# Rows moved by one token in two DMAs, other orders at the joints of a feed-forward block, and one bank for sums and maxima in differential attention

**Profiler page.** One profiled execution on the slowest core, in us unless ns is written; L12 is line 12 of the kernel. 1 busy time (PEld: TensorE's weight loads), 2 busy tenths in 40 slices (PEclk: granted clock), 3 DMA queues, 4 the chain that ended last, 5 costly groups with the idle time before them and its releaser, 6 DMA issues. The chain is left out here.

```text
span 3062.7 us, 59855 instructions
## 1 busy us (share of the span) xinstructions
PE 2432.3 (79%) x20642; PEld 1547.4 (51%) x20734; DVE 2066.7 (67%) x3483; ACT 1554.0 (51%) x2600; POOL 927.3 (30%) x1361
## 2 busy tenths in 40 slices
PE   3599999999957978858779879558888888866667
PEld 1466666666634845637547548322332333344554
DVE  4588888888868668658697486465666565645444
ACT  1466666666635545438555355214444444543443
POOL 1434434434246134200181261112222222212220
PEclk7699999999979999979899899767787778788999
DMA  8566666666412011000120120141111111100000
GB/s 205 128 142 142 144 143 143 142 144 145 119 53 62 8 42 33 9 4 1 44 69 6 26 51 7 52 151 43 31 42 42 40 33 42 37 10 9 9 9 22
DMA packets 248946, 197.74 MB, mean 65 GB/s; under 512 B 60916, under 2 KB 214024, under 8 KB 246504
## 3 DMA queue, kind: packets, MB, share of 16 engines
q1 hardware_dynamic: 248264, 194.80, 25.6%
q10 hardware_dynamic: 544, 1.08, 0.2%
HBM read 114.79 MB, written 62.01 MB: 58 GB/s over the span
## 5 line engine op out<-in xcount | busy, mean ns | idle before, releaser
L2636 ACT ACTIVATE dh_probT<-dh_tt 128x1024 f32<-128x1024 f32 x288 | 291.4, 1028 | 368.8 <-PE dh_tt L2408 368.8
L772 DVE TENSOR_REDUCE ah_negmax<-ah_scores 128x1 f32<-128x1024 f32 x256 | 313.5, 1224 | 8.8
L2569 DVE TENSOR_REDUCE dh_tile_max<-dh_sa 128x8 f32<-128x1024 f32 x192 | 234.7, 1222 | 111.2 <-PE dh_sa L2373 110.7
L817 ACT ACTIVATE ah_prob<-ah_scores,ah_negmax 128x1024 f32<-128x1024 f32 x256 | 284.3, 1110 | 19.0 <-DVE ah_negmax L772 14.2
L669 PE MATMUL ah_turned<-ident_s,ah_prob 128*128 128x128 f32 x2048 | 276.0, 278 | 7.9 <-DVE ah_probT L757 7.4
L801 ACT ACTIVATE ah_probT<-ah_turned 128x512 f32<-128x512 f32 x256 | 153.5, 599 | 236.5 <-PE ah_turned L669 236.4
L847 POOL TENSOR_TENSOR ah_far<-ah_masks,ah_raw 128x512 f32<-128x512 f32 x128 | 134.1, 1048 | 418.2 <-ACT ah_raw L807 413.4
L669 PEld LDWEIGHTS ah_turned<-ident_s,ah_prob 128*128 128x128 f32 x2048 | 234.6, 147 | 22.1 <-issue 15.9
L2437 PE MATMUL dh_outp<-dh_probT,dh_v 128*32 128x512 f32 (+3 forms) x1536 | 234.9, 656 | 3.3 <-ACT dh_outT L2641 2.5
L1247 POOL TENSOR_TENSOR ffn_work<-ffn_work 128x512 f32<-128x512 f32 x128 | 182.9, 1448 | 78.5 <-DVE ffn_work L1209 78.5
L757 DVE COPY ah_probT<-ah_turned 128x512 f32<-128x512 f32 x256 | 175.5, 685 | 30.8 <-PE ah_turned L669 30.7
(11 more groups left out here) (424 smaller groups left out, 5823.7 us busy)
## 6 DMA issues: line engine op xcount, KB each, us to landing
aa_win<-ah_band SPq DMA_DIRECT2D x128, 256.0 KB, 4.2
ah_pwin<-aa_win SPq DMA_DIRECT2D x128, 192.0 KB, 3.3
ah_cwin<-aa_win SPq DMA_DIRECT2D x128, 192.0 KB, 3.6
ffn_v_prev<-ffn_v_own SPq DMA_DIRECT2D x28, 520.0 KB, 4.6
dh_q_s<-df_qh SPq DMA_DIRECT2D x64, 96.0 KB
dh_k_s<-df_kh SPq DMA_DIRECT2D x64, 96.0 KB
dh_q_t<-df_qh SPq DMA_DIRECT2D x64, 96.0 KB, 2.4
dh_k_t<-df_kh SPq DMA_DIRECT2D x64, 96.0 KB, 2.5
```

The costliest lines, as they stand in the source:

```text
L772: dve.tensor_reduce(negmax[:, s % 2:s % 2 + 1], row, AX.X, ALU.max, negate=True).then_inc(max_ready, 1)
L817: act.activation(prob[:, s % 2, :], scores[:, s % 2, :, :].rearrange("p b c -> p (b c)"), ACT.Exp, bias=negmax[:, s % 2:s % 2 + 1], accum_ ...
L2569: dve.tensor_reduce(dst, src, AX.X, ALU.max).then_inc(s_max, 1)
L2636: act.activation(probT[:, j], tt[:, (TS * par + j) % 2], ACT.Exp).then_inc(exp_done, 1)
```

**Timings so far.**

| | before |
|---|---|
| time, median of 3 runs | 3058.29 us (3056.12 to 3058.9) |
| time of the profiled execution | 3064.45 us |
| its span | 3062.7 us |
| granted TensorE clock, mean | 0.882 |
| busy: PE, DVE, ACT, POOL | 2432.3, 2066.7, 1554.0, 927.3 us |
| busy from 2100 to 2660 us: PE, DVE, ACT, POOL | 483.51, 337.36, 271.17, 157.68 us |

**Computes.**

```python
def shift_token(t):                       # second half of the columns comes from the token before
    t1, t2 = jnp.split(t, 2, axis=-1)
    t2 = jnp.pad(t2, ((0, 0), (1, 0), (0, 0)))[:, :-1]
    return jnp.concatenate([t1, t2], axis=-1)
...
def _layer(x, wqkv, qs, ksc, wo, lg, lb, w1, b1, w2, b2):      # feed-forward block, twice per call
    h = shift_token(x)
    ...                                   # q, k, v, rotary, local attention in windows of 64
    x = x + o @ wo
    h = shift_token(x)
    h = (h - mu) / jnp.sqrt(var + 1e-05) * lg + lb
    a, g = jnp.split(h @ w1 + b1, 2, axis=-1)
    x = x + (a * jax.nn.gelu(g, approximate=False)) @ w2 + b2
    return x
...
A1 = jnp.einsum('bhqd,bhkd->bhqk', Q1, K1) * scaling           # differential attention, 8 columns per map
A2 = jnp.einsum('bhqd,bhkd->bhqk', Q2, K2) * scaling           # both causal
attn = softmax(A1) - lam[None, :, None, None] * softmax(A2)
O = jnp.einsum('bhqk,bhkd->bhqd', attn, V)
x = x + O @ Wo
```

**Modification.** In the feed-forward block: the shifting DMA of 127 partitions becomes two, of 112 and 15; `count` comes one round earlier in the window loop; inversion and normalisation of the first half move behind the window loop; the three gates of chunk 0 come ahead of `count(3)`; the second table of the square root is asked for inside chunk 1; the first normalisation is done by DVE alone; weights load behind the scales and the rotary tables; the first rounds of the window loop are in another order. In the differential attention: q and k are padded with zeros to 64 rows on each map; the turned maxima take columns 384 to 511 of `sb`, beside the sums in columns 0 to 271, so that both are made one after the other and both are read before the next scores go into that bank; the PE's order around them is new.

```diff
-        self.ln = Norm(st, x, t.u, 1e-5)
+        self.ln = Norm(st, x, t.u, 1e-5, on_gp=())
...
-        sp.dma_start(h[1:P, lo:end, 64:D], u[0:P - 1, lo:end, 64:D]).then_inc(self.h_stored, 16)
+        for a, b in ((0, 112), (112, P - 1)):
+            sp.dma_start(h[a + 1:b + 1, lo:end, 64:D], u[a:b, lo:end, 64:D]).then_inc(self.h_stored, 16)
...
         self.score(pe, 0)
-        for t in range(NT - 3, NT):
-            qkv.turn(pe, t)
+        qkv.turn(pe, NT - 3)
+        qkv.turn(pe, NT - 2)
         for t in range(1, NT):
             self.score(pe, t)
             if t >= 2:
                 self.times_v(pe, t - 2)
             self.turn(pe, t - 1)
+            if t == 1:
+                qkv.turn(pe, NT - 1)
             if t >= 3:
...
         qkv = self.qkv
+        self.exp(act, 0)
         qkv.keep(act, NT - 2)
-        self.exp(act, 0)
-        qkv.keep(act, NT - 1)
         for t in range(1, NT):
+            if t == 1:
+                self.keep(act, 0)
+                self.exp(act, 1)
+                qkv.keep(act, NT - 1)
+            else:
+                self.exp(act, t)
+                self.keep(act, t - 1)
             if t == NT - 1:
                 glu.root(act, 0)
-            self.exp(act, t)
-            self.keep(act, t - 1)
             if t >= 3:
                 self.keep_o(act, t - 3)
...
             self.largest(dve, t)
-            if t == NT - 1:
-                glu.invert(dve, 0)
             self.lessen(dve, t)
-            if t == NT - 1:
-                glu.apply(dve, 0)
             if t >= 2:
                 self.normalise(dve, t - 2)
             if t >= 4:
                 self.add(dve, t - 4)
-            if t in (10, 14):
-                glu.count(dve, (t - 10) // 4)
+            if t in (9, 13):
+                glu.count(dve, (t - 9) // 4)
             if t == NT - 2:
                 glu.moments_of(dve, 0)
 
...
                 self.gelu(act, c, j)
-            if c == 0:
-                self.root(act, 1)
-            elif c + 1 < NCH:
+                if c == 1 and j == 0:
+                    self.root(act, 1)
+            if 1 <= c < NCH - 1:
...
         win = self.win
+        self.invert(dve, 0)
+        self.apply(dve, 0)
         win.normalise(dve, NT - 2)
         win.add(dve, NT - 4)
         win.normalise(dve, NT - 1)
         self.count(dve, 2)
         win.add(dve, NT - 2)
         win.add(dve, NT - 1)
-        self.gate(dve, 0, 0)
+        for j in range(3):
+            self.gate(dve, 0, j)
         self.count(dve, 3)
         self.moments_of(dve, 1)
-        self.gate(dve, 0, 1)
-        self.gate(dve, 0, 2)
+        self.gate(dve, 1, 0)
         self.invert(dve, 1)
         self.apply(dve, 1)
         for c in range(1, NCH):
-            for j in range(3):
+            for j in range(1 if c == 1 else 0, 3):
                 self.gate(dve, c, j)
             self.add(dve, c - 1)
         self.add(dve, NCH - 1)
 
             @block.sync
             def _(sp):
+                start.sync(sp)
...
+                start.sync(sp)
+                qkvs[0].load_rot(sp)
                 qkvs[0].load_w(sp)
-                qkvs[0].load_rot(sp)
-                start.sync(sp)
                 start.sync_late(sp)
...
-    TROWS = DF_STACK + MAX_ROWS
+    MROW = 3 * P
...
+                sp.wait_ge(s_cleared, 2)
...
-                            rows = slice(m * M2, m * M2 + DF_STACK)
+                            rows = slice(m * M2, m * M2 + M2)
...
                 def s_b(h, par, k):
                     if k == 0:
                         since(pe, ctx_kept, h - 2)
+                        since(pe, m_kept, h)
                         since(pe, s_max, UNITS * h)
-                    elif k == 1:
-                        since(pe, m_kept, h)
-                        pe.wait_ge(s_max, UNITS * h + 2)
                     else:
                         pe.wait_ge(s_max, UNITS * h + 2 * k)
                     score(lambda m: sb[:], k // 2, range(k % 2, k % 2 + 1), par)
 
                 def turn_max(h):
+                    pe.wait_ge(s_max, UNITS * (h + 1))
                     pe.wait_ge(m_split, h + 1)
-                    pe.matmul(sb[0:2 * MAX_ROWS * QT, 0:P], max_parts[:].rearrange("p m r t -> p (m r t)"), identb[:],
+                    pe.matmul(sb[0:2 * MAX_ROWS * QT, MROW:MROW + P], max_parts[:].rearrange("p m r t -> p (m r t)"), identb[:],
                               start=True, stop=True).then_inc(m_turned, 1)
 
                 def turned_scores(h, i, par, j):
...
-                            rows = slice(m * M2, m * M2 + TROWS)
+                            rows = slice(m * M2, m * M2 + M2)
...
                     times_v(h, par, 0)
                     T(5)
+                    T(6)
                     if prev:
                         if more:
                             pe.wait_ge(s_max, UNITS * (n1 + 1))
                         add_parts(h - 1)
+                    if more:
+                        turn_max(n1)
+                    times_v(h, par, 1)
                     if more2:
                         s_b(n2, p2, 0)
-                    times_v(h, par, 1)
-                    T(6)
-                    if more2:
                         s_a(n2, p2, 1)
-                    if more:
-                        turn_after(n1, more2)
                     T(7)
+                    times_v(h, par, 2)
                     if more2:
                         s_b(n2, p2, 1)
-                        s_a(n2, p2, 2)
-                    times_v(h, par, 2)
                     T(8)
                     if more2:
+                        s_a(n2, p2, 2)
+                    times_v(h, par, 3)
+                    if more2:
                         s_b(n2, p2, 2)
-                    times_v(h, par, 3)
 
                 def s_a0(h, par):
                     since(pe, s_max, UNITS * h - 1)
                     score(lambda m: sa[:, m, :], 3, range(2), par)
-
-                def turn_after(h, more2):
-                    if more2:
-                        pe.wait_ge(s_max, UNITS * (h + 1) + 2)
-                    else:
-                        pe.wait_ge(ctx_kept, h - 1)
-                    turn_max(h)
 
                 pe.wait_ge(cast, 2)
                 pe.wait_ge(mask_loaded, 32)
...
+                dve.memset(q_s[:], 0.0).then_inc(s_cleared, 1)
+                dve.memset(k_s[:], 0.0).then_inc(s_cleared, 1)
...
-                    dve.tensor_copy(max_rows[:], sb[0:2 * MAX_ROWS * QT, 0:P]).then_inc(m_kept, 1)
+                    dve.tensor_copy(max_rows[:], sb[0:2 * MAX_ROWS * QT, MROW:MROW + P]).then_inc(m_kept, 1)
...
                         whole_max(n1, p1)
                     if more2:
                         take(n2, p2, 0, 0)
+                    if more:
+                        keep_max(n1, i if par == 0 else i + 1, p1)
                     if prev:
                         keep_ctx(h - 1)
                     if more2:
                         take(n2, p2, 0, 1)
                         take(n2, p2, 1, 0)
-                    if more:
-                        keep_max(n1, i if par == 0 else i + 1, p1)
-                    if more2:
                         take(n2, p2, 1, 1)
                         take(n2, p2, 2, 0)
                         take(n2, p2, 2, 1)
...
-                pool.memset(q_t[:], 1.0).then_inc(cleared, 1)
+                pool.memset(q_t[:], 0.0).then_inc(cleared, 1)
```

More of the change, by code:

```diff
@@ L63, with __init__ @@
 class Norm:
-    def __init__(self, st, x, out, eps, tag=""):
-        self.x, self.out, self.eps = x, out, eps
+    def __init__(self, st, x, out, eps, tag="", on_gp=GP_TILES):
+        self.x, self.out, self.eps, self.on_gp = x, out, eps, on_gp
         self.stats = st.sb("stats" + tag, [P, NT, 6])
@@ L98, in vector @@
         for t in range(NT):
-            if t not in GP_TILES:
+            if t not in self.on_gp:
                 self.apply(dve, t, self.normed_v)
@@ L107, in gpsimd @@
         pool.wait_ge(self.rstd_ready, 1)
-        for t in GP_TILES:
+        for t in self.on_gp:
             self.apply(pool, t, self.normed_p)
@@ L113, in wait_chunk @@
         done = 4 * c + 4
-        on_gp = sum(t < done for t in GP_TILES)
+        on_gp = sum(t < done for t in self.on_gp)
         eng.wait_ge(self.normed_v, done - on_gp)
@@ L1036, in sync_late, with gpsimd @@
             sp.dma_start(t.wo[:, layer], d["L0_ffn_wo"][layer].rearrange("(c p) n -> p c n", p=P)).then_inc(self.wo_loaded, 16)
-    def gpsimd(self, pool):
-        self.ln.gpsimd(pool)
-    def gpsimd_late(self, pool, ident):
+    def gpsimd(self, pool, ident):
         t, filled = self.t, self.filled
@@ L1517, in bias @@
         u, x = self.t.u[:, 4 * c:4 * c + 4, :], self.x[:, 4 * c:4 * c + 4, :]
-        pool.wait_ge(self.win.h_stored, 32 * NCH if c == NCH - 1 else 32 * (c + 1))
+        pool.wait_ge(self.win.h_stored, 48 * (c + 1))
         pool.wait_ge(self.win.h_copied, 4 * (c + 1))
@@ L1538, in count @@
     def count(self, dve, c):
```

(12 more changed lines are left out.)

**Effect.** Run time went down by 5.1%.

| | before | after |
|---|---|---|
| time, median of 4 runs | 3058.60 us (3056.12 to 3060.04) | 2902.53 us (2898.4 to 2906.12) |
| ratio after to before | | 0.949, 95% interval 0.9474 to 0.9507 |
| span of the profiled execution | 3062.7 us | 2896.3 us |
| granted TensorE clock, mean | 0.882 | 0.919 |
| busy: PE, DVE, ACT, POOL | 2432.3, 2066.7, 1554.0, 927.3 us | 2345.2, 2063.5, 1551.5, 921.3 us |

The change takes 156 us off. DVE, ACT and POOL do the same work as before; the PE's busy time falls by 87 us at a higher clock, with about as many instructions.

A forecast was written before the change was run, and what follows sets the result against it. It took a DMA to hold each feed-forward layer and the PE to set the pace in the differential attention. Sum: 3058 - 40 - 42 - 20 + 2 = 2958 us, range 2895 to 3015 us.

The forecast's parts named there:

- three gains: Feed-forward block 40 us, covered waits in the differential attention 42 us, higher PE clock there 20 us.
- The transfer in the feed-forward block: Behind each window loop the 127-partition store holds the layer; cutting it and moving gates gives 10 us per layer, 40 us.
- 2 us per layer for the other orders in the block: Feed-forward block: an earlier `count(2)` and shorter joints give some 2 us in each of four layers.
- The gates moved ahead of the wait: Feed-forward block: chunk 0's gates no longer stand behind the wait, helping return most of the PE's 7.91 us idle.
- The waits in the attention: Differential attention: sums and maxima written together, a product with v behind them, cover 1.3 us in 32 heads, 42 us.
- The clock: Differential attention: fewer waits win back a fifth of the 42% lower-clock time, about 0.6 us per head, 20 us.
- Zero rows count for nothing: Differential attention: zero rows up to 64 add no columns, so nothing is counted for them.
- Clearing q and k: Differential attention: clearing q and k once costs about 2 us.
- The first normalisation and the reordered loads: Feed-forward block: normalisation on DVE alone and the reordered loads are worth little either way.
- The other side: Attention: PE stalls 2.5 us per head before `turn_max` for GpSimd, costing 80 us, about 3098 us; slower by over 0.2%: 0.04.

**Why the prediction was right, and where it was wrong.**

The main cause of the measured 156 us is the differential attention: a head takes 16.84 us in place of 20.33 us, 108 us in 31 intervals, and about two thirds of that are clock. The rest is the feed-forward block, 55 us in two calls (both are read from profiled executions, which lie 166 us apart).

- **The direction and the time.** It forecast 2958 us within 2895 to 3015 us, a gain of 100 us; 2902.5 us, a gain of 156 us, lies near the low edge. Each of its three gains was there, and two were sized too small.
- **The transfer in the feed-forward block: right in kind, too small.** It said that the one DMA of 127 partitions holds each layer and that 10 us per layer come back, 40 us. Issue to reader fell from 9.3 to 3.4 us, and the two calls became 55 us shorter, nearly 14 us per layer. With the cut of the transfer put into the kernel before alone, the two calls became 27 us shorter, nearly 7 us per layer, close to the 8 us that it gave to this wait. The step that was too small is its 2 us per layer for the other orders in the block: with all of them but a single transfer the calls were 22 us shorter than before, 5.6 us per layer. The 22 us were not taken apart further. The gates moved ahead of the wait, from which it expected a part of the gain, did little for the wait itself: in that kernel the PE still idled 6.66 us in the first layer, where it was 7.91 us.
- **The waits in the attention: right in size, for an incomplete reason.** It said that sums and maxima in one bank with a product behind them cover 1.3 us in a head. The PE's idle time fell by 1.25 us, from 2.8 to 1.5 us. But the shared bank alone, in the kernel before, gave a ratio of 1.0001: the wait for the sums grew to 1.10 us and a new one of 0.47 us followed. Products with v put between the later scores gave 1.001 alone and 1.0009 with the bank, since the product then waited for ACT, 1.17 us with both. With T(6), one of the groups of turned scores, moved ahead of the sums as well, a head fell to 18.06 us (ratio 0.9786), though T(6) was not moved by itself. With the scores that wait put ahead of the covering product in the changed kernel, the wait for the sums grew from 0.54 to 1.09 us and the time by 24 us.
- **The clock: the step that failed.** It took a fifth of the time at the lower level as won back, 0.6 us in a head and 20 us in all. Measured are 2.2 us in a head, 70 us over 32 heads: the granted clock went from 0.79 to 0.91, so that the time at 1.2 GHz fell from 8.5 to 3.0 us in a head, by two thirds. In the kernel before it was 6.8 and about 10 us by turns, and the second wait for DVE, the one for the kept maxima, stood at the start of a shorter stretch (1.02 us) and inside a longer one (0.74 us); a head in the middle of the kernel after had 3.4 us of it. Idle time and clock moved together where the order was completed (2.2 us and 0.88, then 1.5 us and 0.91), but not always: zero rows alone raised the clock to 0.86 with 3.3 us idle, and three early heads of the changed kernel kept the full clock with 2.2 us idle. What exactly lets the clock rise is open.
- **Zero rows count for nothing: right in the change, wrong by themselves.** Without them the changed kernel had a ratio of 0.9476 against 0.949. In the kernel before, alone, they gave 0.9915 (0.9899 to 0.9932), at a clock of 0.86 in place of 0.79. Clearing q and k, set at 2 us, is two instructions of 0.91 us on DVE.
- **The first normalisation and the reordered loads.** They were to be worth little. The PE's first product of the first call now starts 10.6 us behind the first statistics, where it was 8.6 us, because the weights land later: a loss of 2 us within the gain of the block.
- **The other side.** A PE that waits for GpSimd's split maxima ahead of the turned maxima did not appear: the stretch of the heads has no such wait of the PE among its waits.

**What to carry to other kernels.**

Parts of an order of instructions can give nothing until another part is there: two of them gave 1.0001 and 1.001 alone and 1.0009 together, and with a third, which was not tried alone, it was 0.9786. So when a part gives nothing, look in the timeline for the wait that took the old one's place. A gap of the PE can cost nearly twice its length where the clock falls behind it, as 0.55 us more in a head cost 1.0 us here at a clock of 0.88 in place of 0.91, so put a product behind whatever waits for another engine. Where a transfer moves rows by one partition, cut it so that the partitions of its large part divide by 16: with 112 and 15 the reader started 3.4 us behind the issue in place of 9.3 us.

**What the runs showed of the hardware that was not expected.**

Score matmuls over 64 rows in place of 48 and 51, the added rows all zero, raised the granted clock of the heads from 0.79 to 0.86 in the order of before and took 0.85% off the time, with the same 386 ns as the median of one matmul. The Trainium skill, in TensorE: Matmul & The Clock Gate, section Step-by-step: what each phase is for, states that the time to load weights goes by columns and that the count of rows doesn't matter there; the traces agree, with 94 ns as the median of the loads of `sb` at 48 and at 64 rows. The gain therefore came by the clock and not by shorter score matmuls or loads.

And loads in another order showed at once in the PE's timeline of the kernel after, at the start of the first call:

```profile
894.30 1.22 PE L1150 MATMUL ffn_banks<-ffn_work,ffn_h 128*128 128x512 f32 x1 [3.60 <-DMA ffn_work<-in_L_ffn_wqkv]
```

The PE waits 3.60 us for the weights that now load behind the scales and the rotary tables.
